# The scans of a state-space layer: dt x is made on packed tiles and doubled by transfers inside SBUF

## The diff under test

dt x of a tile is now made once for each of the 64 channels: the first 512 tokens lie on the lower half of the partitions and the last 512 on the upper (128x512), in place in the loaded x. Four transfers inside SBUF then write it to both halves of dtx2. The packed dt and x are loaded separately, in a ring of three; dt alone is still loaded twice for ScalarE. The first two tiles are made as before, in dtx2 itself. GpSimd makes the packed product after the second u of a tile, two tiles ahead. x for D x is loaded once, in the forward directions alone, into the buffer that holds the stored y in the backward ones. The rows of B for two states are loaded by one transfer in place of two. In the part left out a local variable is renamed.

```diff
@@ -489,6 +489,8 @@
     UP = 3
     HQ = 3
     DT_RING = 3
+    PACK_RING = 3
+    DIRECT = 2
     REP_RING = 6
     HT_RING = 4
     PARTS = 4
@@ -516,7 +518,8 @@
     with ctx:
         sb, ps, sem = memory(nc, ctx)
         dt2 = sb("dt2", [128, DT_RING, SEG])
-        x2 = sb("x2", [128, DT_RING, SEG])
+        dtp = sb("dtp", [128, PACK_RING, CH])
+        xp = sb("xp", [128, PACK_RING, CH])
         dtx2 = sb("dtx2", [128, 2, SEG])
         reps = sb("reps", [128, REP_RING, 2, SEG])
         ccol = sb("ccol", [128, 2, NG, NI, NTB])
@@ -527,18 +530,23 @@
         state = sb("state", [128, SQ * NP])
         yout = sb("yout", [128, 2, CH])
         yprev = sb("yprev", [128, 2, CH])
+        x_tile = yprev[0:DW, :, :].rearrange("p a t -> p (a t)")
         dA = ps("dA", [128, 2, SEG])
         pT = ps("pT", [128, 2, CH])
         ybank = ps("ybank", [128, CH])
         pmask = ps("pmask", [128, CH])
 
         dt_loaded = [sem(f"dt_loaded_{n}") for n in range(DT_RING)]
-        x_loaded = [sem(f"x_loaded_{n}") for n in range(DT_RING)]
+        x_loaded = sem("x_loaded")
+        x_first_loaded = [sem(f"x_first_loaded_{n}") for n in range(DIRECT)]
+        pack_loaded = [sem(f"pack_loaded_{n}") for n in range(PACK_RING)]
+        dtx_loaded = [sem("dtx_loaded_even"), sem("dtx_loaded_odd")]
         rep_loaded = [sem(f"rep_loaded_{n}") for n in range(REP_RING)]
         ccol_loaded = [sem("ccol_loaded_even"), sem("ccol_loaded_odd")]
         yprev_loaded = [sem("yprev_loaded_even"), sem("yprev_loaded_odd")]
         y_stored = [sem("y_stored_even"), sem("y_stored_odd")]
-        dtx_done = [sem(f"dtx_done_{n}") for n in range(DB)]
+        dtx_first = sem("dtx_first")
+        dtx_packed = sem("dtx_packed")
         u_done = sem("u_done")
         exp_done = sem("exp_done")
         scan_done = sem("scan_done")
@@ -560,29 +568,55 @@
             def tokens(step):
                 return ds(segment(step) * SEG, SEG)
 
+            def source(tensor, X, first, size):
+
+                step, db = divmod(X, DB)
+                row = db * DW + (direction(step) // 2 * DI if tensor is dts else 0)
+                return tensor[direction(step) % 2, row:row + DW, ds(segment(step) * SEG + first, size)]
+
             def load_dt(X):
-                step, db = divmod(X, DB)
-                if X >= DT_RING:
-                    sp.wait_ge(exp_done, (X - DT_RING + 1) * NG * NP)
-                    sp.wait_ge(dtx_done[(X - DT_RING) % DB], (X - DT_RING) // DB + 1)
+                need(sp, exp_done, (X - DT_RING + 1) * NG * NP)
+                if DT_RING <= X < DT_RING + DIRECT:
+                    sp.wait_ge(dtx_first, X - DT_RING + 1)
+                for ni in range(NI):
+                    sp.dma_start(dt2[ni * DW:(ni + 1) * DW, X % DT_RING, :], source(dts, X, 0, SEG)).then_inc(dt_loaded[X % DT_RING], 16)
+
+            def load_x_first(X):
+                for ni in range(NI):
+                    sp.dma_start(dtx2[ni * DW:(ni + 1) * DW, X, :], source(xs, X, 0, SEG)).then_inc(x_first_loaded[X], 16)
+
+            def load_pack(X):
+
                 if X == 2 * DB:
                     for late in keep["late_stored"][4:]:
                         sp.wait_ge(late, 16)
                 if X == NSEG * DB:
                     for late in keep["late_stored"][:4]:
                         sp.wait_ge(late, 16)
-                first = direction(step) // 2 * DI + db * DW
-                for ni in range(NI):
-                    sp.dma_start(dt2[ni * DW:(ni + 1) * DW, X % DT_RING, :], dts[direction(step) % 2, first:first + DW, tokens(step)]
-                                 ).then_inc(dt_loaded[X % DT_RING], 16)
+                slot = (X - DIRECT) % PACK_RING
+                old = X - PACK_RING
+                if old >= DIRECT:
+                    sp.wait_ge(dtx_loaded[old % 2], 64 * (old // 2))
+                for half in range(2):
+                    part = slice(half * DW, (half + 1) * DW)
+                    sp.dma_start(dtp[part, slot, :], source(dts, X, half * CH, CH)).then_inc(pack_loaded[slot], 16)
+                    sp.dma_start(xp[part, slot, :], source(xs, X, half * CH, CH)).then_inc(pack_loaded[slot], 16)
+
+            def double_dtx(X):
+
+                sp.wait_ge(dtx_packed, X - DIRECT + 1)
+                need(sp, u_done, (X - 1) * 4)
+                for half in range(2):
+                    product = xp[half * DW:(half + 1) * DW, (X - DIRECT) % PACK_RING, :]
+                    for ni in range(NI):
+                        sp.dma_start(dtx2[ni * DW:(ni + 1) * DW, X % 2, half * CH:(half + 1) * CH], product).then_inc(dtx_loaded[X % 2], 16)
 
             def load_x(X):
                 step, db = divmod(X, DB)
-                if X >= DT_RING:
-                    sp.wait_ge(y_started, X - DT_RING + 1)
-                for ni in range(NI):
-                    sp.dma_start(x2[ni * DW:(ni + 1) * DW, X % DT_RING, :], xs[direction(step) % 2, db * DW:(db + 1) * DW, tokens(step)]
-                                 ).then_inc(x_loaded[X % DT_RING], 16)
+                if backwards(step):
+                    return
+                need(sp, y_started, X)
+                sp.dma_start(x_tile, source(xs, X, 0, SEG)).then_inc(x_loaded, 16)
 
             def load_reps(step, j):
                 k = direction(step)
@@ -590,22 +624,21 @@
                 if n >= REP_RING:
                     old_step, old_j = divmod(n - REP_RING, 4)
                     sp.wait_ge(u_done, (old_step * DB + DB - 1) * 4 + old_j + 1)
-                for m in range(2):
-                    for ni in range(NI):
-                        row = (k // 2) * 2 * NSTATE + (2 * j + m) * NI + ni
-                        sp.dma_start(reps[ni * DW:(ni + 1) * DW, rep_slot(step, j), m, :],
-                                     rows[k % 2, row:row + 1, tokens(step)].broadcast_to([DW, SEG])
-                                     ).then_inc(rep_loaded[rep_slot(step, j)], 16)
+                for ni in range(NI):
+                    row = (k // 2) * 2 * NSTATE + 2 * j * NI + ni
+                    sp.dma_start(reps[ni * DW:(ni + 1) * DW, rep_slot(step, j), :, :],
+                                 rows[k % 2, row:row + NI + 1:NI, tokens(step)].unsqueeze(0).broadcast_to([DW, 2, SEG])
+                                 ).then_inc(rep_loaded[rep_slot(step, j)], 16)
 
...
             def y_place(X):
 
@@ -625,27 +658,31 @@
                     return
                 before = forward_step(step) * DB + db
                 sp.wait_ge(y_stored[before % 2], 64 * (before // 2 + 1))
-                need(sp, y_started, X - 1)
+                need(sp, y_started, X if X == NK // 2 * NSEG * DB else X - 1)
                 for m in range(4):
                     sp.dma_start(yprev[m * TB:(m + 1) * TB, X % 2, :].rearrange("p (b d) -> p b d", d=DW), y_place(X)[m]
                                  ).then_inc(yprev_loaded[X % 2], 16)
 
             load_dt(0)
-            load_x(0)
+            load_x_first(0)
             load_reps(0, 0)
             load_ccol(0)
             for j in range(1, 4):
                 load_reps(0, j)
             load_dt(1)
-            load_x(1)
+            load_x_first(1)
+            load_x(0)
+            load_pack(2)
             for X in range(TILES + 2):
                 step, db = divmod(X, DB)
+                if DIRECT <= X + 1 < TILES:
+                    double_dtx(X + 1)
                 if X + 2 < TILES:
                     load_dt(X + 2)
                 if X >= 2:
                     store_y(X - 2)
-                if X + 2 < TILES:
-                    load_x(X + 2)
+                if X + 3 < TILES:
+                    load_pack(X + 3)
                 if X + 1 < TILES:
                     load_yprev(X + 1)
                 if step + 1 < STEPS:
@@ -656,25 +693,32 @@
                     if db == 2:
                         load_reps(step + 1, 2)
                         load_reps(step + 1, 3)
+                if X + 1 < TILES:
+                    load_x(X + 1)
             for parity in range(2):
                 sp.wait_ge(y_stored[parity], 64 * (TILES // 2))
 
         @block.gpsimd
         def _(pool):
+            def make_dtx_first(X):
+                pool.wait_ge(dt_loaded[X], 32)
+                pool.wait_ge(x_first_loaded[X], 32)
+                nc.gpsimd.tensor_tensor(dtx2[:, X, :], dt2[:, X, :], dtx2[:, X, :], ALU.mult).then_inc(dtx_first, 1)
+
             def make_dtx(X):
-                pool.wait_ge(dt_loaded[X % DT_RING], 32 * (X // DT_RING + 1))
-                pool.wait_ge(x_loaded[X % DT_RING], 32 * (X // DT_RING + 1))
-                need(pool, u_done, (X - 1) * 4)
-                nc.gpsimd.tensor_tensor(dtx2[:, X % 2, :], dt2[:, X % DT_RING, :], x2[:, X % DT_RING, :], ALU.mult
-                                        ).then_inc(dtx_done[X % DB], 1)
+                slot = (X - DIRECT) % PACK_RING
+                pool.wait_ge(pack_loaded[slot], 64 * ((X - DIRECT) // PACK_RING + 1))
```

(25 more changed lines are left out.)

## The program it belongs to

```python
def step(hs, inp):
    xt, dt, Bt, Ct = inp
    dA = jnp.exp(dt[..., None] * As)
    hs = hs * dA + (dt * xt)[..., None] * Bt[:, :, None, :]
    y = jnp.einsum('bkdn,bkn->bkd', hs, Ct)
    return (hs, y)
...
ys = ys + xs * Ds.reshape(K, d)[None, :, :, None]
y0 = ys[:, 0] + ys[:, 2, :, ::-1]
y1 = ys[:, 1] + ys[:, 3, :, ::-1]
```

## The kernel as it stood

| | us |
|---|---|
| median of 3 runs (lowest, highest) | 1392.54 (1391.78, 1393.27) |
| profiled execution's own time | 1390.19 |
| its span, slowest core (all cores) | 1388.4 (1374.2 to 1388.4) |
| GpSimd busy over the span | 1045.9 (75%) |
| VectorE busy | 1117.4 (80%) |
| ScalarE busy | 957.1 (69%) |
| TensorE matmul busy | 1006.6 (73%) |
| DMA, mean rate | 125 GB/s |

### Its profile

The page is one execution under the profiler, slowest core; times in us unless marked ns, Lnnn a source line. Parts: engine busy times, 40 slices in busy tenths (PEclk is TensorE's granted clock), DMA queues, the critical chain, the costliest instruction groups (busy, mean ns, idle before and its releaser), DMA issues. The chain is left out here.

```text
span 1388.4 us, 40931 instructions; the slowest of 8 cores (1374.2 to 1388.4 us)
## 1 busy us (share of the span) xinstructions
PE 1006.6 (73%) x17694; PEld 759.3 (55%) x17694; DVE 1117.4 (80%) x993; ACT 957.1 (69%) x1375; POOL 1045.9 (75%) x372
## 2 busy tenths in 40 slices
PE   4984027787878878787788777697777778564676
PEld 2331026675767766676666666575665656322364
DVE  3880059999999999999899999999899999225677
ACT  2447028797878888797788879788888889332124
POOL 0000059999999999999999999999999999024204
PEclk9998558999999999999989999999999999865766
DMA  3129986655556565746666585657647650580001
GB/s 70 45 61 294 266 179 142 148 119 140 127 115 152 123 152 117 165 116 139 121 143 156 140 157 141 163 137 158 154 112 155 147 125 14 109 151 0 1 1 46
DMA packets 140698, 173.51 MB, mean 125 GB/s; under 512 B 98694, under 2 KB 108646, under 8 KB 139238
## 3 DMA queue, kind: packets, MB, share of 16 engines
q1 hardware_dynamic: 139654, 160.41, 51.3%
q10 hardware_dynamic: 864, 10.49, 2.4%
HBM read 135.71 MB, written 35.13 MB: 123 GB/s over the span
## 5 line engine op out<-in xcount | busy, mean ns | idle before, releaser
L679 POOL TENSOR_TENSOR u<-dtx,reps 128x2048 f32<-128x2048 f32 x192 | 875.9, 4587 | 11.5 <-DMA reps<-rows 11.1
L727 DVE TENSOR_TENSOR_SCAN arena<-dA,state,u 128x1024 f32<-128x1024 f32 x288 | 656.7, 2331 | 35.5 <-POOL u L679 28.7
L803 PE MATMUL pT<-ident,arena 128*128 128x128 f32 x3072 | 480.4, 304 | 139.6 <-DVE arena L727 65.4
L752 ACT ACTIVATE dA<-dt,Aneg 128x1024 f32<-128x1024 f32 x384 | 431.8, 1125 | 167.5 <-DVE arena L727 139.0
L803 PEld LDWEIGHTS pT<-ident,arena 128*128 128x128 f32 x3072 | 403.8, 197 | 203.0 <-ACT hT L758 99.9
L758 ACT ACTIVATE hT<-pT 128x512 f32<-128x512 f32 x768 | 418.1, 595 | 45.4 <-PE pT L803 44.4
L816 PE MATMUL ybank<-hT,arena 128*32 128x64 f32 x12288 | 282.3, 229 | 121.4 <-ACT hT L758 93.7
L816 PEld LDWEIGHTS ybank<-hT,arena 128*32 128x32 f32 x12288 | 204.5, 114 | 190.0 <-ACT hT L758 128.2
L727 DVE TENSOR_TENSOR_SCAN arena<-dA,u 128x1024 f32<-128x1024 f32 x96 | 213.6, 2271 | 63.6 <-POOL u L679 59.1
L668 POOL TENSOR_TENSOR dtx<-dt,x 128x1024 f32<-128x1024 f32 x48 | 114.4, 2383 | 173.1 <-DMA x<-xs 173.1
L709 DVE TENSOR_TENSOR arena<-pmask,ccol 128x512 f32<-128x512 f32 x128 | 80.7, 671 | 0.8 <-PE ybank L816 0.8
(11 more groups left out here) (137 smaller groups left out, 593.8 us busy)
## 6 DMA issues: line engine op xcount, KB each, us to landing
reps<-rows SPq DMA_DIRECT2D x256, 256.0 KB, 7.7
dt<-dts SPq DMA_DIRECT2D x96, 256.0 KB, 4.8
x<-xs SPq DMA_DIRECT2D x96, 256.0 KB, 4.6
ytok<-yout SPq DMA_DIRECT2D x192, 64.0 KB, 3.4
dts<-arena ACTq DMA_DIRECT2D x4, 2048.0 KB, 28.2
yprev<-ytok SPq DMA_DIRECT2D x96, 64.0 KB, 3.6
xs<-p_by_rows SPq DMA_DIRECT2D x8, 384.0 KB, 3.0
xs<-arena SPq DMA_DIRECT2D x2, 1536.0 KB, 12.7
```

The lines of the kernel that those rows point to most:

```text
L679: nc.gpsimd.tensor_tensor(u[:, P % UP, :, :], dtx2[:, X % 2, :].unsqueeze(1).broadcast_to([128, 2, SEG]), reps[:, rep_slot(step, j), :, :] ...
L727: nc.vector.tensor_tensor_scan(h[:, G % HQ, np, turn], dA[:, U % 2, turn], u[:, U // 2 % UP, U % 2, turn], state[:, col:col + 1] if step % ...
L752: nc.scalar.activation(dA[:, U % 2, :], dt2[:, X % DT_RING, :], ACT.Exp, scale=keep["Aneg"][:, col:col + 1]).then_inc(exp_done, 1)
L803: last = nc.tensor.transpose(pT[:, n % 2, m * 128:(m + 1) * 128], quad[:, 4 * b + m:NP * SEG:TB], keep["ident"][:, :])
```

## On the chip

Run time went up by 0.71%.

| | before | after |
|---|---|---|
| median, us (lowest, highest) | 1392.9 (1391.78, 1395.05) | 1404.96 (1401.79, 1406.16) |
| ratio, 95% interval | | 1.0071 [1.0038, 1.0104] |
| spans of the eight cores in the profiled execution, us: mean, slowest | 1382.5, 1388.4 | 1387.2, 1403.1 |

The kernel became slower by 12 us where 32 us of gain were forecast. In the two profiled executions the mean core lost 5 us and the slowest 15: before, GpSimd set the pace of the scans on all cores alike; now the cores differ.

The account below looks back on a forecast made before the run. The prediction took GpSimd to bound the scans: its saving of at most 51 us was limited by VectorE's floor to 41, less 9 for bubbles, a 32 us gain to 1361 us, 8 times in 10 between 1349 and 1384.

Parts of the forecast that it names:

- its relief: In the scans: halving dt x saves GpSimd 1.1 us a tile, at most 51 us; VectorE's floor allows 41, less bubbles 32.
- The added transfers: Packed loads, undoubled forward x load and 0.5 MB a tile of SBUF copies: hidden, with some 19 us until GpSimd wants them.
- The rival that was named: In the scans: copies land behind reps, GpSimd waits about 4 us in two tiles of three; about 1465 us; slower 0.11.
- the chain from GpSimd to VectorE: In the scans: GpSimd idles 0.4 us ahead of its products u, while VectorE waits 34.0 us for u.
- the sum: Over the scans: 41 us allowed by VectorE's floor less 9 us of bubbles, a gain of 32 us.
- The start: Start of the scans, where DMA is the bound: may lose a few us.
- The bubbles between GpSimd and VectorE: In the scans: mask products on one tile in three and three u buffers leave 0.2 us a tile, 9 us in all.

## Afterwards

### Why the prediction was wrong

The change was forecast at 1361 us, 32 below the kernel before, and measured at 1404.96, 12 us above its 1392.9.

**GpSimd was the bound, and its relief was forecast as 32 us.** This held. With half of the product dt x left out in the kernel before, and nothing else changed, it took 1366.95 us, 27 us less; the packed product measured 1283 ns for 2381. After that VectorE set the pace, as forecast, at a level close to GpSimd's.

**The added transfers were forecast to be hidden.** This step failed. They were weighed only by whether the copies land before GpSimd wants them, and there the forecast held: GpSimd waited 5.3 us for copies in 800. The rival that was named, GpSimd standing for the copies, was not the loss either. The loss is on TensorE, which has short gaps at fixed places of its program, where it waits for its next block of 256 instructions: all 1217 gaps of over 1.5 us in the profiled executions stand at one place in a period of 256 instructions, and 1194 of them end 1.2 to 1.8 us after a packet of the instruction queue. In the forward half they were 13.9 us a core before and 57.5 after, and ScalarE, VectorE and GpSimd then wait in turn behind each (7.61, 7.82 and 6.69 us behind one of 7.89). The forecast read the chain from GpSimd to VectorE and never asked what transfers do to the supply of instructions.

**The merged loads of the rows of B were in no term of the sum.** The forecast doesn't mention them. Together with the doubling copies they are the main cause of the measured outcome, by what they do to that supply: with those loads split again into two of 256 KB, and GpSimd's first packed product moved behind the fourth u of tile 0 so that the start isn't held up, the kernel took 1372.18 us, a ratio of 0.9844 [0.9797, 0.9891]; with that start and merged loads it took 1393.17, 0.9990 [0.9966, 1.0015]. That is 20 us, and in the profiled executions the forward gaps were 30.6 for 58.8 us. Most of the loss takes both. With the merged loads kept and the copies left out the ratio was 0.9877 [0.9831, 0.9924], 16 us better, so which of the two weighs more is not shown; merged loads added alone to the kernel with the half product changed next to nothing (1364.77 us for 1366.95). After the change, a block of instructions that was due while loads of these rows were under way began 5.29 us late in the mean, and 1.23 us late otherwise; before, 2.83 and 0.95; with the loads split, 3.91 and 1.60. Cutting the copies to an eighth of their bytes, or leaving out the forward x load, changed the forward half by 1.4 us and 0.4 us.

**The start was forecast to lose a few us.** Under-sized: it lost 10 us (tile 0 took 41.3 us for 31.7), since GpSimd's first packed product stands ahead of the third u of tile 0 and its loads come last in the queue, a wait of 14.23 us. Moving that product behind the fourth u brought the ratio from 1.0071 to 0.9990.

**The bubbles between GpSimd and VectorE.** 9 us were allowed for them, with no row behind the 0.2 us a tile. The half product alone lies 5 us from the forecast's 32, but it also has 31.1 us of instruction gaps that can't be parted from the bubbles, so that it lies as near is in part luck.

The metric adds to all this: it takes the slowest core. In the profiled executions the mean core lost 5 us and the slowest 15. Where GpSimd paced all cores, the forward half took 477.7 to 478.0 us on each; after, it took 478.8 to 497.8.

What stays open: why merged loads beside copies hold a block of instructions back longer than either does alone. That the merged loads are queued in 4.14 us in place of 7.03, so that what follows finds more ahead of it, fits the later landing of dt (8.1 us for 5.0), but is argued: the trace doesn't tell which DMA engine a packet is on, and so not what stood ahead of it. Why the gaps of the backward half are smaller (14.6 us a core after the change) the trace does show: there 36% of the packets came over 4 us late, and 33% in the forward half, but TensorE took 7.7 us (median) for its 256 instructions and 6.9 in the forward half, so a late block is more often in time.

### What to carry to other kernels

Before relieving the engine that sets the pace, list the short waits that its pace hides on the others, gaps put down to issue above all: they become the new bound, and differ from core to core. A transfer is not priced by its own landing alone; look at what else shares the DMA engines at that moment, the instructions of an engine with many short ones among it, and test the merging of transfers by itself in the company that it will have. In an engine's program, work for a later tile must not stand ahead of work whose data are already there, at the start above all.

### What the runs showed of the hardware

TensorE's gaps do not follow the mean busy share of the DMA engines: in the stretch from 215 to 690 us core 0 had 59 us of gaps at a share of 0.79 with the loads of the rows of B merged, and 28 us at 0.77 with them split; with only the half product in place of the change it had 37.5 us at 0.62. They follow what is under way when a block of instructions is due: with the change it began over 4 us late in 77% of the cases with a load of these rows under way, and in 3% of the others.

TensorE's instructions come in blocks over a DMA queue of their own: the kernel after lists 139 packets and 2.28 MB on its queue q8, 16.4 KB a packet, for 35,654 instructions. The Trainium skill, "Runtime: NRT & Kernel Launch", section "Instruction fetch mechanics", says that the sequencer refills 16 KiB blocks over its own DMA queue and that crossing a block is mostly hidden. The trace agrees on the size; here the crossing was not hidden: it cost TensorE 57.5 us a core in 23 forward tiles after the change, and 13.9 us before. The Trainium skill, "DMA: Bandwidth & Descriptors", section "Queues, rings and completion order", says that each DMA engine takes turns between its queues by whole packets; that would let busy data queues delay a block of instructions, and no run here shows the packet that stood ahead of one.

A lower granted clock of TensorE went with the gaps: in the forward stretch of core 0 it was 0.89 with 59 us of gaps and 0.94 with 28. Around the gap of 7.89 us it was 0.50, the level of 1.2 GHz, from 335 to 337.5 us, where the first eight transposes took 1.97 us; from 340 to 346 us it was 1.00, the level of 2.4 GHz, and the eights from 339.21 us on took 1.16 to 1.20 us.
